# A 1024-wide product in three-pass fp32r: seven block products instead of eight on three of its four pairs of inner chunks

### What does this kernel compute?

```python
# x (64, 64, 1024), cond (64, 128), weight (64, 16, 9), c_weight (64, 128), all float32
y = conv1d(x, weight, padding=4, groups=4) + (cond @ c_weight.T)[:, :, None] + bias[None, :, None]
z = einsum('bsd,od->bso', y, W) + b                # W (1024, 1024)
u = einsum('bsd,edr->ebsr', y, A)                  # 8 experts of rank 16
m = einsum('ebsr,ero,e->bso', u, B, p_scores)
gamma = minimum(0.5 * norm(z) / (norm(m) + 1e-6), 1.0)      # norms over the last axis
return x + z + gamma * m
```

### What does the change do?

Of the 8 inner chunks of z, chunks 0 to 5 are taken as three pairs (i, i + 3). With the two tiles of rows and the two halves of the columns, each pair is a product of 2 by 2 blocks, now done with seven block products (Winograd's order of Strassen's scheme) instead of eight; chunks 6 and 7 stay as they were. Combinations of the weights (T1 to T3 and N4) are made once; for this 12 pieces of W are loaded a second time. Combinations of y (S1 to S4) are made in each step on VectorE and split on ScalarE and VectorE. Steps 0 and 1 of z still go the old way (`classical`), the other 14 by the new one.

The four results of z lie in four PSUM banks. A shared partial sum is passed on by ScalarE copies from bank to bank, and TensorE accumulates onto a bank that was written before (`onto`); biases are also put there ahead of the matmuls, for z and for the convolution, by ScalarE. The product P5 is kept in SBUF and added by VectorE. The convolution has one bank instead of two, its odd part another. Every engine's order in a step is new; the first steps and the last pass are written out, and the warming matmuls ahead of the first step are fewer in the first place (8 and 7 wide ones instead of 46) and 8 instead of 23 in the second.

```diff
+SU = 3
+PLAIN = 2 * SU
+MAIN, TWICE = 3 * SU, 2 * (KT - PLAIN) + SU
+B11, B21, B22, N4 = range(4)
+T1, T2, T3 = range(3)
+S1, S2, S3, S4 = range(4)
+PIECES = (((0, 1), (3, 4), (6, 7), (2, 5)), ((0, 1), (3, 4), (6, 7), (5, 2)))
+WARM = 8
...
+        def loop(engine, step):
+            step(3, 0, 1)
+            with engine.Fori(0, (STEPS - 6) // 2) as pair:
+                step(pair * 2 + 4, 1, pair + 1)
+                step(pair * 2 + 5, 0, pair + 2)
+            step(LAST - 1, 1, (LAST - 2) // 2)
+            step(LAST, 0, (LAST - 1) // 2)
...
+            sp.wait_ge(w_pool_ready, 4)
+            sp.wait_ge(w_ready, 2)
+            sp.wait_ge(sum_ready, 1)
+            for i in range(SU):
+                for place, (k, h) in ((t_raw[:, T1, i, :], (i, 0)), (t_raw[:, T2, i, :], (i + SU, 1)),
+                                      (t_raw[:, T3, i, :], (i, 1)), (n4_raw[:, i, :], (i + SU, 0))):
+                    sp.dma_start(place, raw_piece(k, h)).then_inc(t_loaded[i], 16)
...
+            def onto(ps, pairs):
+                return three(ps, pairs, first=False, seeded=True)
...
+            def conv_odd(t, g):
                 pe.wait_ge(x_lo_ready, group_count(t, g))
-                if not (isinstance(t, int) and (t, g) == (1, 0)):
-                    pe.wait_ge(odd_biased, odd_count(t, g) - 1)
-                pe.wait_ge(conv_biased, group_count(t, g) - 2)
-                for c, ps in enumerate((odd_ps, conv_ps[g % 2][:, 0, :, :], conv_ps[g % 2][:, 1, :, :])):
-                    cols = slice(c * ODD, (c + 1) * ODD)
-                    mm = three(ps.rearrange("p n i -> p (n i)") if c else ps[:, :, :].rearrange("p n i -> p (n i)"),
-                               [(toep_hi[:, g, c, :], toep_lo[:, g, c, :],
-                                 xs_hi[:, g % 2, cols], xs_lo[:, g % 2, cols])])
-                    if c == 0:
-                        mm.then_inc(odd_done, 1)
+                pe.wait_ge(conv_seeded, group_count(t, g) - 1)
+                three(odd_side[:, 0:ODD], [window(g, 1)]).then_inc(odd_done, 1)
...
+            def conv_rest(t, g):
+                pe.wait_ge(conv_seeded, group_count(t, g))
+                for s in range(2):
+                    mm = onto(conv_bank(t, g)[:, :, s, :], [window(g, 2 * s)])
                 mm.then_inc(conv_done, 1)
...
+            def classical(f, par, w, h, chunks):
+                return onto(z_ps[:, 2 * w + h, :],
+                            [(y_tile(y_hi, s_hi, f, par, k, w), y_tile(y_lo, s_lo, f, par, k, w),
+                              w_block(w_hi, wc_hi, k, h), w_block(w_lo, wc_lo, k, h)) for k in chunks])
+            def plain(f, par, w, h):
+                return classical(f, par, w, h, range(PLAIN, KT))
+            def product(bank, left, right):
+                return onto(z_ps[:, bank, :], [(*left(i), *right(i)) for i in range(SU)])
...
             def step(t, par, turn):
+                f, r = t - 1, t - 3
+                pe.wait_ge(y_lo_ready, 4 * f + 2)
+                pe.wait_ge(z_seeded[0], f + 1)
+                product(0, y_of(par, 0, 0), w_of(B11)).then_inc(p1_done, 1)
+                m(f - 1, 1)
+                conv_odd(t, 0)
+                pe.wait_ge(z_seeded[1], f + 1)
+                product(0, y_of(par, SU, 0), w_of(B21))
+                plain(f, par, 0, 0).then_inc(z_done[0], 1)
+                conv_rest(t, 0)
+                u(f, par)
+                pe.wait_ge(s_lo_ready, 2 * r + 2)
+                product(1, s_of(S2), t_of(T2)).then_inc(p6_done, 1)
+                pe.wait_ge(e_seeded, r + 1)
+                product(0, s_of(S1), t_of(T1)).then_inc(p5_done, 1)
+                pe.wait_ge(u_lo_ready, f + 1)
+                conv_odd(t, 1)
+                pe.wait_ge(z_seeded[2], f + 1)
+                product(2, s_of(S3), t_of(T3)).then_inc(p7_done, 1)
+                conv_rest(t, 1)
+                conv_odd(t, 2)
+                product(1, s_of(S4), w_of(B22))
+                plain(f, par, 0, 1).then_inc(z_done[1], 1)
                 m(f, 0)
+                conv_rest(t, 2)
+                conv_odd(t, 3)
+                pe.wait_ge(z_seeded[3], f + 1)
+                product(2, y_of(par, SU, 1), w_of(N4))
+                plain(f, par, 1, 0).then_inc(z_done[2], 1)
+                conv_rest(t, 3)
+                plain(f, par, 1, 1).then_inc(z_done[3], 1)
+            loop(pe, step)
...
+            def first_seed(g):
+                act.wait_ge(rows_ready, 1)
+                act.wait_ge(opened, g + 1)
+                copy(conv_bank(0, g).rearrange("p n s i -> p n (s i)"),
+                     row_add[:, g, 0:NB].unsqueeze(2).to_broadcast([P, NB, J])).then_inc(conv_seeded, 1)
+            def seed(t, g):
+                act.wait_ge(odd_done, odd_count(t, g))
+                act.wait_ge(y_turned, group_count(t, g) - 1)
+                for n in range(NB):
+                    put = act.activation(conv_bank(t, g)[:, n, :, :],
+                                         odd_ps[:, n, :].unsqueeze(1).to_broadcast([P, 2, I]), ACT.Identity,
+                                         bias=row_add[:, g, bass.ds(t * NB + n, 1)])
+                put.then_inc(conv_seeded, 1)
...
+            def s_high(f, g0):
+                act.wait_ge(s_steps, 8 * f + 4 * g0 - 12)
+                act.wait_ge(z_done[1], f)
+                copy(s_hi[:, :, :, :].rearrange("p j i (n g0 o) -> p g0 (j i) n o", n=NB, g0=2)[:, g0],
+                     s_raw[:, :, :, :, :].rearrange("p j i n o -> p (j i) n o")).then_inc(s_hi_ready, 1)
...
+            def pass_on(src, dst, done, f):
+                act.wait_ge(done, f - 1)
+                act.wait_ge(z_squared[dst], f)
+                copy(z_ps[:, dst, :], z_ps[:, src, :]).then_inc(z_seeded[dst], 1)
+            def seed_e(f):
+                act.wait_ge(z_squared[0], f + 1)
+                act.wait_ge(b_differs, 1)
+                copy(z_ps[:, 0, :], half_of(b_rows, 1)).then_inc(e_seeded, 1)
+            def keep_e(f):
+                act.wait_ge(p5_done, f - 1)
+                act.wait_ge(z_squared[3], f)
+                copy(e_kept[:, :], z_ps[:, 0, :]).then_inc(e_ready, 1)
+            def seed_a(f):
+                act.wait_ge(e_ready, f - 2)
+                copy(z_ps[:, 0, :], half_of(b_rows, 0)).then_inc(z_seeded[0], 1)
...
             def step(t, par, turn):
                 f = t - 1
+                more = not is_step(t, LAST)
+                pass_on(0, 1, p1_done, f)
+                if is_step(t, 3):
+                    y_high(f, par, 3)
+                square_bank(f - 1, 2)
+                seed(t, 0)
+                s_high(f, 1)
+                if not is_step(t, 3):
+                    square_zb(f - 1, 1)
+                square_m(f - 1, 1)
+                square_bank(f, 0)
                 u_high(f)
+                seed_e(f)
                 x_high(t, 2)
+                y_high(t, 1 - par, 0)
+                pass_on(1, 2, p6_done, f)
+                keep_e(f)
+                seed(t, 1)
+                pass_on(2, 3, p7_done, f)
+                seed(t, 2)
+                seed_a(f + 1)
                 x_high(t, 3)
+                y_high(t, 1 - par, 1)
+                square_zb(f, 0)
                 square_m(f, 0)
+                seed(t, 3)
                 if more:
                     x_high(t + 1, 0)
+                y_high(t, 1 - par, 2)
+                s_high(t, 0)
                 if more:
                     x_high(t + 1, 1)
+                y_high(t, 1 - par, 3)
+            loop(act, step)
...
+            def sums(f, g0):
+                done = 8 * f + 4 * g0 - 16
+                one, two = (yt[:, s, :, :].rearrange("p n (k o) -> p k n o", k=KT) for s in (g0, 2))
+                dve.wait_ge(y_turned, group_count(f, 2 + g0))
+                if not is_step(4 * (2 * f + g0), 16):
+                    dve.wait_ge(s_lo_ready, 2 * f + g0 - 4)
+                dve.tensor_tensor(s_raw[:, S1], two[:, 0:SU], two[:, SU:PLAIN], ALU.add).then_inc(s_steps, 1)
+                dve.tensor_tensor(s_raw[:, S3], one[:, 0:SU], two[:, 0:SU], ALU.subtract).then_inc(s_steps, 1)
+                dve.wait_ge(s_steps, done + 1)
+                dve.tensor_tensor(s_raw[:, S2], s_raw[:, S1], one[:, 0:SU], ALU.subtract).then_inc(s_steps, 1)
+                dve.wait_ge(s_steps, done + 3)
+                dve.tensor_tensor(s_raw[:, S4], one[:, SU:PLAIN], s_raw[:, S2], ALU.subtract).then_inc(s_steps, 1)
+            def s_low(f, g0):
+                dve.wait_ge(s_hi_ready, 2 * f + g0 - 3)
+                place, high = (v[:, :, :, :].rearrange("p j i (n g0 o) -> p g0 (j i) n o", n=NB, g0=2)[:, g0]
+                               for v in (s_lo, s_hi))
+                rest(place, s_raw[:, :, :, :, :].rearrange("p j i n o -> p (j i) n o"), high).then_inc(s_lo_ready, 1)
...
+            def add_z(f, par, j, turn, squared=False):
+                w, h = divmod(j, 2)
+                dve.wait_ge(x_loaded[par][w], 16 * turn + 16)
```

(249 more changed lines are left out.)

732 lines of the change are left out of this document (397 added, 335 removed).

### What does the profiler show before the change?

The page is one execution under the profiler, slowest core; times in us unless marked ns, Lnnn a source line. Parts: engine busy times, 40 slices in busy tenths (PEclk is TensorE's granted clock), DMA queues, the critical chain, the costliest instruction groups (busy, mean ns, idle before and its releaser), DMA issues.

```text
span 535.9 us, 8074 instructions
## 1 busy us (share of the span) xinstructions
PE 520.8 (97%) x2777; PEld 449.2 (84%) x2777; DVE 347.6 (65%) x543; ACT 184.8 (34%) x292; POOL 209.8 (39%) x196
## 2 busy tenths in 40 slices
PE   7789999999999999999999999999999999999994
PEld 7677888888888888888888888888888888888883
DVE  5998485784747667474775748577474767748423
ACT  6463343323433323342332424332243332333211
POOL 2673444243444325344233544324344432533220
PEclk9989999999999999999999999999999999999998
DMA  8715242231414223132231413223141422331101
GB/s 282 313 41 194 82 157 80 100 119 59 157 39 154 82 83 132 59 131 65 105 130 47 169 44 133 79 98 118 59 159 38 156 80 98 118 99 63 54 21 58
DMA packets 20892, 56.98 MB, mean 106 GB/s; under 512 B 2320, under 2 KB 2960, under 8 KB 20880
## 3 DMA queue, kind: packets, MB, share of 16 engines
q1 hardware_dynamic: 20880, 56.83, 30.3%
HBM read 40.05 MB, written 16.78 MB: 106 GB/s over the span
## 4 chain that ended last, share of the span: by engine, by line
PE 91%; DVE 5%; issue 3%; POOL 1%; ACT 0%; DVEq 0%; POOLq 0%
PE z_ps L276 62%; PE conv_ps L276 8%; PE side L276 8%; PE m_ps L276 8%; PE odd_ps L276 4%; PE m_ps L340 1%; DVE yT_lo L543 1%; DVE wt_lo L543 1%; DVE xs_lo L543 1%; POOL x_keep L749 0%; DVE yt L566 0%; DVE y L578 0%; DVE a_lo L543 0%; DVE y L558 0%; PE side L359 0%
## 5 line engine op out<-in xcount | busy, mean ns | idle before, releaser
L276 PE MATMUL z_ps<-wt_hi,yT_hi 128*128 128x512 f32 x512 | 200.3, 391 | 3.7 <-DVE yT_lo L543 3.7
L762 POOL TENSOR_TENSOR x_in<-x_in 128x256 f32<-128x256 f32 x120 | 100.9, 863 | 259.7 <-DMA x_in<-in_xc 259.7
L276 PE MATMUL z_ps<-wt_lo,yT_hi 128*128 128x512 f32 x512 | 200.1, 391 | 0.0
L276 PE MATMUL z_ps<-wt_hi,yT_lo 128*128 128x512 f32 x512 | 199.2, 389 | 0.0
L276 PEld LDWEIGHTS z_ps<-wt_hi,yT_hi 128*128 128x128 f32 x512 | 96.4, 188 | 22.1 <-POOL wt_lo L769 2.4
L276 PEld LDWEIGHTS z_ps<-wt_hi,yT_lo 128*128 128x128 f32 x512 | 96.2, 188 | 20.6
L276 PEld LDWEIGHTS z_ps<-wt_lo,yT_hi 128*128 128x128 f32 x512 | 96.4, 188 | 17.0
L425 ACT ACTIVATE xs_hi<-x_in 128x768 fp32r<-128x768 f32 (+1 forms) x62 | 52.1, 841 | 149.5 <-PE conv_ps L276 143.5
L749 POOL TENSOR_TENSOR x_keep<-x_keep,zb 128x1024 f32<-128x1024 f32 x29 | 70.7, 2438 | 32.3 <-DVE zb L599 32.3
L425 ACT ACTIVATE yT_hi<-yt 128x512 fp32r<-128x512 f32 x64 | 40.5, 633 | 121.1 <-DVE yt L566 121.1
L543 DVE TENSOR_TENSOR xs_lo<-x_in,xs_hi 128x768 fp32r<-128x768 f32 (+1 forms) x62 | 72.4, 1168 | 5.0 <-ACT xs_hi L425 4.8
(11 more groups left out here) (67 smaller groups left out, 628.6 us busy)
## 6 DMA issues: line engine op xcount, KB each, us to landing
x_keep<-in_x SPq DMA_DIRECT2D x32, 512.0 KB, 3.8
x_in<-in_xc SPq DMA_DIRECT2D x62, 258.0 KB, 2.7
out<-x_keep SPq DMA_DIRECT2D x31, 512.0 KB, 2.6
stage<-in_w SPq DMA_DIRECT2D x4, 512.0 KB, 6.3
x_keep<-in_w SPq DMA_DIRECT2D x4, 512.0 KB, 10.5
stage<-in_xc SPq DMA_DIRECT2D x2, 258.0 KB, 5.3
zb<-in_toep SPq DMA_DIRECT2D x4, 128.0 KB, 4.7
b_rows<-in_b SPq DMA_DIRECT2D x1, 512.0 KB, 9.4
```

Of the source, the lines that this page charges most:

```text
L276: mm = pe.matmul(ps, a, b, start=(first and i == 0 and k == 0), stop=(last and i == len(pairs) - 1 and k == 2))
L762: pool.tensor_tensor(differences(t, g, s), even_blocks(t, g)[:, :, s:s + I], odd_blocks(t, g), ALU.subtract).then_inc(differences_ready, 1)
```

### How fast was the old version?

| | |
|---|---|
| time, median of 3 | 539.21 us (537.73 to 540.06) |
| profiled execution | 538.0 us, its span 535.9 us |
| granted TensorE clock, mean | 0.994 |
| TensorE matmul busy | 520.8 us (97%) |
| VectorE busy | 347.6 us (65%) |
| ScalarE busy | 184.8 us (34%) |
| GpSimd busy | 209.8 us (39%) |
| chain that ended last | PE 91%, DVE 5%, issue 3%, POOL 1% |

### Did it help?

Run time went down by 3.4%.

The changed kernel takes 520.38 us (519.25 to 520.88, four runs) against 538.55 us: a ratio of 0.966, 95% interval 0.963 to 0.969, or 18.2 us less. Its profiled execution has a span of 518.4 us, 17.5 us less than the 535.9 us of before; TensorE is busy for 499.0 us (96%), VectorE for 388.4 us, ScalarE for 328.1 us, GpSimd for 197.5 us.

The account below looks back on a forecast made before the run. TensorE's matmul count was taken to bound the loop: 539.2 - 28.7 (fewer matmuls) + 3 (bank waits) + 3 (ahead of the loop) = 516.5 us, range 508 to 529 us, with a chance of 0.89 of faster.

Parts of the forecast that it names:

- TensorE bounds the loop and the count sets the period: In the loop: matmul count alone explains the 31.78 us step; nine fewer wide matmuls save 2.05 us, 28.7 us over 14 steps.
- Waits for handed-over banks cost 0.2 us a step: In the loop: TensorE waits in order for banks, slacks 0.5 to 1.5 us; charged 0.2 us a step, 3 us in all.
- Both other engines fit into the step: In the loop: ScalarE's load rises to about 22.5 of 29.7 us, VectorE's to near 21.5 us; both fit.
- The stretch ahead of the loop costs 3 us: Ahead of the loop: twelve GpSimd sums with splits, and the first convolution waiting for bias rows, add 3 us.
- The strongest counter-case: In the loop: late ScalarE copies make four handovers each stop TensorE 0.7 us, 39.2 us over 14 steps; 556 us; slower 0.07.

### Why was the prediction right, and where its sum was off?

The kernel became faster because each of 14 steps runs nine wide matmuls fewer on a TensorE that hardly waits. A step fell from 31.78 to 30.1 us; with nine wide matmuls put back in each step, and nothing else undone, the period was 31.80 us and the time 544.3 us, above the 538.4 us of before beside it. The new order of the engines is thus no part of the gain: with the old count of matmuls it is slower than the kernel before.

Point by point:

- *TensorE bounds the loop and the count sets the period.* Right. 99 wide matmuls at 228 ns and 60 narrow ones at 119.7 ns make 29.75 us; measured were 30.1 us.
- *Waits for handed-over banks cost 0.2 us a step.* The term was too small: about 0.35 us. Of 13 steps, TensorE waited in 11 for a bias that ScalarE copies into a bank (0.3 us each) and in 6 for the split of the sums on VectorE (1.3 us in all), both within the two products behind u. So 13 steps gave 21.8 us; the count alone makes 26.7 us, and the count less the charge 24.1 us. When eight matmuls were taken off another product, only about 0.5 of 1.82 us a step came back, as TensorE then waited 1.1 us for a seed that this product had been covering: in this kernel a product is also the time in which a handover takes place.
- *Both other engines fit into the step.* Right, with their loads the other way round: forecast were 22.5 us for ScalarE and 21.5 us for VectorE, measured were 19.6 and 23.7 us in a stretch of 30 us. Four of ScalarE's seeds take 1.11 us in a row, less than four times their 0.34 us; each of VectorE's sums takes 0.34 to 0.90 us, the long ones beside GpSimd.
- *The stretch ahead of the loop costs 3 us.* The term that was mis-sized most: 7.1 us. TensorE's waits there grew from 7.9 to 12.8 us. Two causes were named, the twelve weight sums with their splits, and a wait of the first convolution for the bias rows. The second was next to nothing: the convolution starts at 7.36 us against 7.18 us. The first is real: with the sums and eight of the twelve loads of weights left out the kernel took 517.30 us instead of 520.38 us, and the stretch ended 1.9 us earlier in the profile; with new orders ahead of the loop as well it ended 4.2 us earlier (516.61 us). The orders without that changed nothing that the time shows (520.09 us), and full clock in the two stretches that ran at 0.50 made no difference to the end (104.94 against 104.68 us). A wait removed came back at the next engine that was held. Of the rest, 0.93 us is the u of step 1, which runs 33 matmuls instead of 24 (3.80 against 2.87 us); some 2 us stay unassigned.
- *Not in the sum:* the tail is some 0.7 us shorter (2.8 us off the last step and tail, of which nine matmuls are 2.05 us).

With the measured terms the sum is -21.8 - 2.8 + 7.1 = -17.5 us of span, where -22.7 us of time was forecast; the outcome lay 3.9 us above the predicted 516.5 us and inside the range.

The strongest counter-case, four handovers each stopping TensorE for 0.7 us, did not occur: of ScalarE's bank copies only the bias behind u comes late in the loop, by 0.3 us.

### What carries over to other kernels?

Where the count of matmuls times their measured spacing makes up the period, it also forecasts the period after matmuls are taken out, as long as the ones taken out covered no handover; check it by putting the same number back. A busy share of 100% alone doesn't show that, as short waits hide in it. One-off work ahead of a loop is not free because an engine shows idle time there: ask which in-order queue it joins, and what stands behind it. Here, removing one wait of a chain whose next link was also held gained nothing, so such stretches are tested with several links released together.

### What did the runs show of the hardware?

VectorE's sums of two SBUF operands take longer beside GpSimd's subtractions. From two timelines of the changed kernel, 220 to 223 us (start us, us), VectorE and then GpSimd:

```profile
220.56 0.79 DVE L892 TENSOR_TENSOR s_raw<-yt 128x192 f32<-128x192 f32 x1
221.28 0.89 DVE L893 TENSOR_TENSOR s_raw<-yt 128x192 f32<-128x192 f32 x1
222.09 0.34 DVE L895 TENSOR_TENSOR s_raw<-s_raw,yt 128x192 f32<-128x192 f32 x1
```

```profile
220.25 0.89 POOL L1110 TENSOR_TENSOR x_in<-x_in 128x256 f32<-128x256 f32 x1
221.22 0.73 POOL L1113 TENSOR_TENSOR x_in<-x_in 128x256 f32<-128x256 f32 x1
```

The two that start while a subtraction of GpSimd runs take 0.79 and 0.89 us, the one that starts behind them 0.34 us. Of the 112 such sums in the run, the 46 that started with 0.57 us or more of a GpSimd subtraction still to run took 0.78 to 0.90 us; the other 66, three of which started together with one, took 0.34 to 0.36 us. The Trainium skill's page "SBUF — State Buffer" (section "SBUF: two separate sides") says that such an operation and a GpSimd operation lock one shared port pair in turn; these rows fit that.

The two stretches behind waits ahead of the loop ran at a granted clock of 0.50 (1.2 GHz), and with warming matmuls in the waits the same stretches ran at 1.00 (2.4 GHz). With the same matmuls ahead of them, the narrow matmuls of the first convolutions stood 0.12 us apart in the changed kernel's profile and 0.21 us apart in that of the kernel with the first splits of y moved forward, although the granted clock reads 1.00 there in both. The page "TensorE: Matmul & The Clock Gate" of the Trainium skill (Part 1) says that how many matmuls run cold differs from run to run of one kernel; no run here shows that, as these are profiles of two kernels, one each.
